# Moving the value weighting from GpSimd to VectorE and ScalarE, two small copies from ScalarE to VectorE, and the gather ring from 10 lanes of 6 units to 8 of 7

## The diff under test

The values of a step are weighted by VectorE (4 heads, was 2) and ScalarE (4 heads, was 3); GpSimd weights none (was 3), and its wait and the semaphore are gone. Two small copies out of PSUM, `datarow` (240 elements of one partition) and `cs` (128 x 2), once per batch each, move from ScalarE to VectorE, in front of the instructions that read them. The ring becomes 8 lanes of 7 units instead of 10 of 6, so `KEEP_K` falls from 5 to 4 and `KEEP_V` stays 20. The gathers use 16 semaphores instead of 10, and their waits stand in the loop over the two halves of a step.

```diff
-LANES, UNITS = 10, 6
+LANES, UNITS = 8, 7
 KEEP_K = LANES // 2
 KEEP_V = LANES * (UNITS - 2) // 2
-GS = LANES
+GS = 2 * LANES
...
-W_DVE, W_POOL = 2, 3
+W_DVE, W_POOL = 4, 0
...
                 def gathers(s):
-                    b = s // G
-                    if s % G == 0:
-                        wait(pool, s_idx[b % 3], 16 * (b // 3 + 1))
-                    wait(pool, s_redd, s - KEEP_K + 1)
-                    wait(pool, s_reda, s - KEEP_K + 1)
-                    wait(pool, s_pv, s - KEEP_V + 1)
                     for n in (2 * s, 2 * s + 1):
+                        b = n // J
+                        if n % J == 0:
+                            wait(pool, s_idx[b % 3], 16 * (b // 3 + 1))
+                        wait(pool, s_redd, s - KEEP_K + 1)
+                        wait(pool, s_reda, s - KEEP_K + 1)
+                        wait(pool, s_pv, s - KEEP_V + 1)
                         pool.indirect_dma_start(...)
...
-                    u = it - LAG
-                    if u >= 0:
-                        j = 2 * u % J
-                        wait(pool, s_wts, u // G + 1)
-                        wait(pool, s_oht, u + 1)
-                        vp = v_at(u)[:, :, W_DVE:W_DVE + W_POOL, :]
-                        wp = wts[:, u // G % 2, :].rearrange("p (h j) -> p j h", h=HEADS)[:, j:j + 2, W_DVE:W_DVE + W_POOL]
-                        nc.gpsimd.tensor_tensor(vp, vp, wp.unsqueeze(3).to_broadcast([P, 2, W_POOL, DZ]), ALU.mult).then_inc(s_wp, 1)
...
-                        wait(pe, s_wp, u + 1)
...
-                    d = stage(it, 1)
-                    if d is not None:
-                        wait(act, s_endT, d + 1)
-                        wait(act, s_carry, 2 * d)
-                        wait(act, s_cin, d)
-                        nc.scalar.activation(datarow[...], ps_w[...], ACT.Copy).then_inc(s_dat, 1)
-                    d = stage(it, 2)
-                    if d is not None:
-                        wait(act, s_cc, d + 1)
-                        wait(act, s_df, d)
-                        nc.scalar.activation(cs[0:ROWS, :], ps_m[0:ROWS, cc_at:cc_at + 2], ACT.Copy).then_inc(s_cs, 1)
...
                 def row_scans(b):
+                    wait(dve, s_endT, b + 1)
+                    wait(dve, s_carry, 2 * b)
+                    v.tensor_copy(datarow[...], ps_w[...]).then_inc(s_dat, 1)
...
                 def maxima(b):
                     m = masks[0:ROWS, b % 2]
                     wait(dve, s_cc, b + 1)
+                    v.tensor_copy(cs[0:ROWS, :], ps_m[0:ROWS, cc_at:cc_at + 2]).then_inc(s_cs, 1)
```

More of the change, by code:

```diff
@@ L717, in _ @@
                         wait(act, s_wd, G * (b - 1))
-                        wait(act, s_wp, G * (b - 1))
                         wait(act, s_wa, G * (b - 1))
@@ L757, in row_scans @@
                 def row_scans(b):
+                    wait(dve, s_endT, b + 1)
+                    wait(dve, s_carry, 2 * b)
+                    v.tensor_copy(datarow[0:1, 1:2 * ROWS + 1].rearrange("a (n w) -> a n w", n=2)
+                                  .rearrange("a n (h j) -> a n h j", h=HEADS)[:, :, :, 0:J - 1],
+                                  ps_w[0:1, 0:2 * P].rearrange("a (n w) -> a n w", n=2)[:, :, 0:ROWS]
+                                  .rearrange("a n (h j) -> a n h j", h=HEADS)[:, :, :, 0:J - 1]).then_inc(s_dat, 1)
                     wait(dve, s_dat, b + 1)
```

## The computation

```python
q = (h @ Wq).reshape(n, H, DK)
k = (h @ Wk).reshape(n, H, DK)
v = (h @ Wv).reshape(n, H, DK)
e = jnp.einsum('ehd,ehd->eh', k[src], q[dst]) / np.sqrt(DK)
m = jax.ops.segment_max(e, dst, num_segments=n)
ex = jnp.exp(e - m[dst])
z = jax.ops.segment_sum(ex, dst, num_segments=n)
attn = ex / z[dst]
a = jax.ops.segment_sum(attn[:, :, None] * v[src], dst, num_segments=n).reshape(n, DM)
x = _layernorm(h + a @ Wo, ln1_g, ln1_b)
f = jax.nn.relu(x @ W1 + b1) @ W2 + b2
out = _layernorm(h_in + _layernorm(x + f, ln2_g, ln2_b))
```

## Baseline

| | |
|---|---|
| time before, median of 3 | 2779.38 us (2772.05 to 2781.73) |
| the profiled execution, its own time | 2781.73 us |
| span of the profile | 2779.9 us |
| busy in the span | PE 89%, DVE 78%, ACT 66%, POOL 60% |

### Its profile

The page is one execution under the profiler, slowest core; times in us unless marked ns, Lnnn a source line. Parts: engine busy times, 40 slices in busy tenths (PEclk is TensorE's granted clock), DMA queues, the critical chain, the costliest instruction groups (busy, mean ns, idle before and its releaser), DMA issues. The chain is left out here.

```text
span 2779.9 us, 52316 instructions
## 1 busy us (share of the span) xinstructions
PE 2462.9 (89%) x9682; PEld 1445.3 (52%) x9682; DVE 2170.4 (78%) x4316; ACT 1841.7 (66%) x10551; POOL 1657.8 (60%) x1651
## 2 busy tenths in 40 slices
PE   9999999788998888888878888888889886999997
PEld 3444444245555555555545555555555554555554
DVE  5114222399998899889988998899989984999997
ACT  1111111288998889789987898799889983544443
POOL 3001000387787777678876787787777862565665
PEclk9999999899999999999999999999999998999999
DMA  4445332598888788788877887788878871344442
GB/s 170 161 108 173 117 116 112 202 315 266 283 298 258 250 289 284 247 267 287 289 243 245 289 284 262 252 294 288 281 254 275 289 242 50 118 127 127 124 124 92
DMA packets 250169, 608.21 MB, mean 219 GB/s; under 512 B 56179, under 2 KB 92147, under 8 KB 249758
## 3 DMA queue, kind: packets, MB, share of 16 engines
q0 software_dynamic: 130960, 435.20, 46.0%
q1 hardware_dynamic: 117774, 167.97, 20.4%
q10 hardware_dynamic: 1152, 2.10, 0.2%
HBM read 735.92 MB, written 176.96 MB: 328 GB/s over the span
## 5 line engine op out<-in xcount | busy, mean ns | idle before, releaser
L573 POOL DMA_INDIRECT ring<-kv_tab,idx x880 | 955.7, 1086 | 217.2 <-issue 178.7
L665 PE MATMUL ps_a<-ring,oht 128*128 128x260 f32 x3520 | 887.9, 396 | 106.1 <-DVE R L802 95.0
L713 ACT ACTIVATE ring<-ring 128x64 f32<-128x64 f32 x3520 | 844.5, 242 | 150.5 <-DVE ring L736 149.6
L665 PEld LDWEIGHTS ps_a<-ring,oht 128*128 128x128 f32 x3520 | 656.9, 195 | 339.5 <-issue 250.1
L615 PE MATMUL ps_qx<-qr,oh 128*128 x2640 | 668.7, 391 | 166.0 <-DMA qr<-q_d 106.4
L688 ACT ACTIVATE ring<-ring,wts 128x65 f32<-128x65 f32 x2640 | 673.6, 335 | 0.0
L713 ACT ACTIVATION_READ_ACCUMULATOR ring<-ring 128x1 f32 x3520 | 660.3, 188 | 0.0
L736 DVE TENSOR_TENSOR ring<-ps_qx,ring 128x1024 f32<-128x1024 f32 x440 | 533.7, 1213 | 65.6 <-PE ps_qx L615 53.4
L594 POOL TENSOR_TENSOR ring<-ring,wts 128x390 f32<-128x390 f32 x440 | 373.8, 849 | 228.2 <-DVE oht L729 221.8
L615 PEld LDWEIGHTS ps_qx<-qr,oh 128*128 128x128 bf16 x2640 | 258.9, 101 | 449.6 <-issue 231.0
L802 DVE SCALAR_TENSOR_TENSOR R<-R,keep_t,ps_a 128x520 f32 x440 | 329.0, 748 | 67.5 <-PE ps_a L665 38.8
(11 more groups left out here) (150 smaller groups left out, 2385.7 us busy)
## 6 DMA issues: line engine op xcount, KB each, us to landing
qr<-q_d SPq DMA_DIRECT2D x440, 384.0 KB
a_d<-R SPq DMA_DIRECT2D x440, 260.0 KB
locb<-loc_d SPq DMA_DIRECT2D x220, 128.0 KB
kv_tab<-ring SPq DMA_DIRECT2D x49, 516.0 KB, 2.7
ring<-in_x SPq DMA_DIRECT2D x98, 256.0 KB, 2.7
q_d<-ring POOLq DMA_DIRECT2D x49, 384.0 KB, 2.6
ring<-kv_tab,idx POOLq DMA_INDIRECT x880
ring<-a_d SPq DMA_DIRECT2D x49, 260.0 KB, 3.4
```

Of the source, the lines that this page charges most:

```text
L573: pool.indirect_dma_start(out=row_at(n), out_offset=None, in_=kv_tab, in_offset=bass.IndirectOffsetOnAxis(ap=idx[:, b % 3, n % J:n % J + 1 ...
L665: ins = nc.tensor.matmul(ps_a[:, n, 0:W // 2], oht[:, u % 2, i, :], vv[:, i, 4 * n:4 * n + 4, :].rearrange("p h d -> p (h d)"), start=(i = ...
L713: ins = nc.scalar.activation(prod, prod, ACT.Copy, accum_out=est[:, s // G % 2, h, j + i:j + i + 1])
```

## Expected

The prediction took VectorE to set the pace of the edge stage, with ScalarE close behind. From 2779 us, 143 us of added VectorE work less 35 us of idle time given back left about 2885 us, range 2825 to 2950.

## Measured

Change in run time: +1.8%.

The changed kernel takes 2827.85 us (median of 4, 2821.05 to 2829.14), the kernel before on the same chip 2777.06 us. The ratio is 1.0178, with a 95% interval of 1.0153 to 1.0204: slower, by about 51 us between the medians. The profiled span grew from 2779.9 to 2819.5 us, only 39.6 us, since the execution profiled before was the slowest of its four and the one profiled after is faster than the median of its own.

A forecast was written before the change was run, and what follows sets the result against it.

The forecast's parts named there:

- VectorE as the bound: Edge stage: VectorE, busy 447 us of 500, sets the pace, with ScalarE at 426.
- The price of the longer multiply: VectorE's weighting grows from 260 to 520 elements: about 0.25 us a step, 110 us over 440 steps.
- The copies: Two copies moved to VectorE, 55 times each at 0.4 us and 206 ns: together 33 us more.
- What is given back: VectorE's idle time before the product (51 us) and the add to R (67 us) shrinks by 35 us.
- ScalarE close behind: Edge stage: two more scalings bring ScalarE's step to about 3.85 us, close behind VectorE; some waits between them are added.
- The smaller gather lead costs nothing: Gathers in the changed ring: the smaller lead costs nothing, as three steps are still ahead.
- GpSimd's relief frees nothing: Edge stage: GpSimd, busy 376 us, has the most room, so what it gives up frees nothing others wait for.

## Looking back

### Why the prediction was right in direction and too high in size

The words used here: in each step of the edge stage VectorE does the product (k times the spread q), the add of TensorE's sum to `R`, its share of the sums and of the weighting, the scatter one-hot (for TensorE's sum), and in every second step the one-hot with which TensorE spreads q. The idle time spoken of is VectorE's, before the product, the add and the last of these, called "the one-hot", from 560 to 2400 us.

**What set the time.** The kernel became 1.8% slower, 51 us, because VectorE, which sets the pace of the edge stage, got about 134 us more to do, while the time that it had spent idle before the product, the add and the one-hot shrank by 95 us between the two traces, from 160 to 66, and by some 83 us if the medians are taken (134 less 51). That VectorE's load alone does both is shown by the kernel before with each scatter one-hot written twice: VectorE busy 137 us more, idle 101 us less (90 by the medians, 137 less 47), 1.6% slower, with the work of ScalarE and GpSimd, the ring and the copies untouched.

**VectorE as the bound: right.** It was busy 447 us of 500 in the stage and is busy 480 us now. A batch of 8 steps in which it never stood idle took 29.59 us before and takes 32.15 us now. GpSimd's busy time fell by 428 us over the span, and the kernel was slower all the same.

**The price of the longer multiply: right.** It was put at 0.25 us a step, 110 us in all. The multiply went from 415 to 686 ns, and the sum of its durations rose by 119 us. The Trainium skill, "VectorE: DVE Perf Modes", section "The TRN2 errata", gives (N + 151) cycles at 0.96 GHz for an fp32 `tensor_tensor` add; by that an estimate for 260 and 520 elements is 428 and 699 ns. These multiplies, with 415 and 686 ns, lie 3% and 2% below it.

**The copies: nearly right.** Put at 33 us, they took 384 and 138 ns, 28.7 us in all. Moved alone they made the kernel 0.5% slower, 13 us, so about half of their price was given back. On top of the moved weighting they cost 26 us (2825.6 beside 2799.9), nearly all of it: by then little idle time was left to give.

**What is given back: the step that failed.** Of VectorE's idle time 35 us were to come back. It was 83 to 95 us. That term is nearly the whole miss; the load, put at 143 us, was 134. That 2779 + 143 - 95 gives the measured 2828 us is partly luck, since the 9 us too much of load and the 12 us by which the 95 us exceed the fall by medians nearly cancel. Two things were overlooked. First, the idle time before the one-hot, 41.5 us, was left out of the sum; it went to 5.7. Second, this idle time did not behave as a fixed tax on each step. TensorE waited 31 times for a q block, which a DMA brings, 106.4 us in all; it waited 17 times and 44.9 us after the change, and 51.6 us with the one-hot written twice. Also with VectorE's work as it was and only ScalarE's step longer (its fourth head moved to it) these waits fell to 52.6 us. So these waits shrink with a longer step, whichever of the two engines makes it longer. The reading is that a longer step puts off the moment at which the block is needed and, at the same bytes, thins the traffic (269 to 265 GB/s in the stage); the two were not separated. All runs with a VectorE step of about this length, whatever else they change, end between 59 and 71 us of idle time: 65.7 in the changed kernel, 71.4 in it with the old ring, 69.9 with the weighting alone, 59.4 with the one-hot written twice. For the one-hot's share, and for part of the add's, the profile names no releaser, so what was late there stays open. On the q blocks a page bears: by the Trainium skill, "DMA: Bandwidth & Descriptors", section "Queues, rings and completion order", each DMA engine takes turns between its queues packet by packet, so a q block would share the engines with the gathers in flight. No run here shows the turns. With the ring changed alone, which releases the gathers one step later, the q waits were 13.6 us, but that kernel was also 4.8% slower, so this does not separate the later gathers from the slower pace.

**ScalarE close behind: right, and it has a price of its own.** Its step was put at 3.85 us and is 3.83 us, beside 4.02 us a step for VectorE in a batch without idle time (it was 3.70). Giving ScalarE its fourth head and leaving VectorE's work as it was made the kernel 0.6% slower: ScalarE was then the busiest (484 us of 500, VectorE 456), TensorE waited for the scalings, and VectorE stood idle 116 us before the add instead of 68. In the changed kernel that idle time is 38 us, as VectorE's own mean step is again the longer one. So the two prices are not added. The prediction expected some such waits but had no term for them.

**The smaller gather lead costs nothing: right for the whole change, for a reason that the prediction did not give.** In the changed kernel the product waited 1.2 us for gathers in all, and with the old ring put back it has a ratio of 1.022 to the kernel before instead of 1.018. But the ring alone, on the kernel before, made it 4.8% slower, 134 us. Three steps ahead were enough for the gathers to land (the product waited 2.0 us for them there too); they were not what suffered. A gather released one step later makes GpSimd stand until ScalarE's last sum: its gathers waited 320 us for these sums, where it had been 4. The multiply behind the gathers in the same queue, which TensorE needs, is late with them: TensorE's idle time before its sum rose from 106 to 352 us. What comes late from there seems to lengthen VectorE's instructions, which showed 158 us more busy time at the same count. With the multiply gone from GpSimd nothing that TensorE's sum needs stands behind the gather. That the multiply's place is the cause is read from these waits and from the pair of runs with and without the multiply. That pair also differs in the longer steps of VectorE and ScalarE, which by themselves could hide a later gather; neither an order of GpSimd's work with the multiply first nor the new ring beside the one-hot written twice was tried.

**GpSimd's relief frees nothing: right with the old ring, wrong as a general statement.** With the old ring, moving the weighting away cost 1.4%. With the new one, moving the weighting and the copies is what makes the ring affordable: the ring alone stands at 1.048, with both moved at 1.018. The three parts of the change are therefore not independent: alone they cost 4.8%, 1.4% and 0.5%, together 1.8%.

### What to carry to other kernels

Where the pacing engine has idle time, ask of each wait if it is a delay that recurs in every step or something that comes late for a deadline: here the second kind shrank when the step grew, so added work cost less than its duration (about a third of 148 us came through). That it grows again when the step shrinks, so that work taken away gives less than its duration, is likely by the same reasoning but was not tried. Count all groups with idle time before them, also those with no releaser named. Before a buffer is made shallower, look not only at whether the data still lands in time but at what stands behind the issuing instruction in its engine's queue; and judge parts of a change in the company that they will have, since a part that costs 4.8% alone can cost nothing beside another. Compare idle times of two traces only after asking how far the two executions lie from their medians: here that alone was worth 11 us of a change of 51.

### What the runs showed of the hardware that was not expected

- An instruction's shown duration seems to hold waits: on VectorE the 128x8 `selF` instruction took 220 ns on average in the kernel before and 1209 ns with the ring alone, with the same operands; the profile lists no idle time before it. Busy time that rises with unchanged work is to be read by mean ns.
- With the ring alone, a gather's issue on GpSimd began 0.74 us after ScalarE's last sum had ended (1609.34 to 1610.08), where TensorE's sum began 0.21 us after GpSimd's multiply.
- TensorE's granted clock in the stretch from 1300 to 1800 us, a mean over the stretch and mostly at the upper of its two levels (2.4 GHz), was 0.96 before, with TensorE busy 425 us of 500, and 0.99 in the changed kernel (420 us) and with the one-hot written twice (421 us); with the ring alone it was 1.00 (398 us). What this gives back was not measured by itself: the means of the two large groups of matmuls fell by 5 and 3 ns in the changed kernel, about 19 us of TensorE's busy time.
